# Local attention: values projected per token in place of folded value-output weights

## The diff under test

The values of a unit are projected (`values`, two matmuls of 512 columns), kept as tokens by 1024 (VN), and a copy shifted down by one window (VS) is made by DMA. The mixing becomes small matmuls, for each pair of heads, window and head, in quarters of the array, whose output is 1024 features by tokens in two PSUM banks (kept in OTL). The output projection takes 8 matmuls of 128 rows with Wo. Folding the weights, turning the tokens and their copies go away, and the orders on TensorE change with them.

```diff
-                def turn_x(g, back):
-
-                    pe.wait_ge(s_prod.sem, s_prod.at(g, back))
-                    pe.wait_ge(s_square.sem, s_square.at(g, SQUARED[back]))
-                    c0 = PAD + g % TILES * P - back * WIN
-                    pe.transpose(UP[back][:, SPARE], ZA[:, c0:c0 + P], ident[:, :]).then_inc(s_xturned.sem, 1)
+                def values(g, c):
+
+                    l, t = divmod(g, TILES)
+                    pe.wait_ge(s_wv[l % 2].sem, 16 * (l // 2 + 1))
+                    pe.wait_ge(s_prod.sem, s_prod.at(g, c))
+                    pe.wait_ge(s_square.sem, s_square.at(g, SQUARED[c]))
+                    pe.matmul(UP[c][:, :], ZA[:, cols(t)], WV[l % 2][:, c * 512:c * 512 + 512], start=True, stop=True).then_inc(s_vproj.sem, 1)
...
-                    r = rows(wl)
-                    pe.matmul(HEAD[i][:, :], XK[g % 2][r, 1 - wp, :], PT[r, :, wp * DH:(wp + 1) * DH], start=True, stop=True).then_inc(s_heads.sem, turns_done(g, i))
...
+                def heads(g):
+
+                    pe.wait_ge(s_pkept.sem, s_pkept.at(g))
+                    for kept in s_vkept:
+                        pe.wait_ge(kept.sem, kept.at(g))
+                    pe.wait_ge(s_vshift[g % 2].sem, shifted(g))
+                    for pr in range(PAIRS):
+                        for wp in range(2):
+                            v = (VS, VN)[wp][g % 2]
+                            for wl in range(2):
+                                if 2 * wl + wp in windows(g % TILES):
+                                    for e in range(2):
+                                        m = pe.matmul(HEAD[wl][rows(e), pr * DH + wp * WIN:pr * DH + wp * WIN + WIN], v[rows(wl), pr * P + e * DH:pr * P + e * DH + DH], PT[rows(wl), pr, wp * DH + e * WIN:wp * DH + e * WIN + WIN], start=True, stop=True, tile_position=(wl * DH, e * DH))
+                                    if pr == PAIRS - 1 and wp == 1:
+                                        m.then_inc(s_heads.sem, 1)
...
-                    for h in range(first, last + 1):
-                        m = pe.matmul(MISC[:, part(t, Y)], WU[l % 2][:, h, :], YS[:, h, part(t)], start=h == 0, stop=h == HEADS - 1)
...
+                    for pr in range(PAIRS):
+                        m = pe.matmul(MISC[:, part(t, Y)], WO[l % 2][:, pr, :], OTL[:, pr, part(t)], start=pr == 0, stop=pr == PAIRS - 1)
...
-                def vo(l, both):
...
-                    for i in range(4):
-                        for q in both:
-                            pr = 4 * (q // 2) + i
-                            m = pe.matmul(vo_bank(l, q)[:, i * P:(i + 1) * P], WVT[rows(q % 2), pr, :], WO[rows(q % 2), pr, :], start=True, stop=True)
...
                     if here(k - 2) and k < TOTAL:
-                        attn_out(k - 2, last=7)
+                        attn_out(k - 2)
                     if here(k - 1):
                         scores(k - 1, 0)
                         scores(k - 1, 1)
-                    if here(k - 2) and k < TOTAL:
-                        attn_out(k - 2, first=8)
...
                     if here(k):
+                        values(k, 0)
                         front(k, 2)
                         front(k, 3)
-                        turn_x(k, 0)
-                        turn_x(k, 1)
...
                     if here(k):
+                        values(k, 1)
                         turn_qk(k, 1)
-                    for i in turns(k - 1):
-                        heads(k - 1, i)
+                    if here(k - 1):
+                        heads(k - 1)
...
-                def keep_x(g):
-                    act.wait_ge(s_xturned.sem, s_xturned.at(g, 0))
-                    act.activation(XK[g % 2][:, 0, :], UP[0][:, SPARE], ACT.Copy).then_inc(s_xkept[0].sem, 1)
+                def keep_v(g):
+                    act.wait_ge(s_vproj.sem, s_vproj.at(g, 0))
...
+                    act.activation(VN[g % 2][:, 0:512], UP[0][:, :], ACT.Copy).then_inc(s_vkept[0].sem, 1)
...
-                    act.activation(YS[:, :, w * WIN:(w + 1) * WIN], HEAD[i][:, :].rearrange('p (h q) -> p h q', h=HEADS), ACT.Copy).then_inc(s_hkept[0].sem, 2 if i == 2 and 0 not in turns(g) else 1)
+                def keep_mix(g, wl):
...
+                    act.activation(OTL[:, :, wl * DH + n0:wl * DH + DH], HEAD[wl][:, :].rearrange('p (r n) -> p r n', r=PAIRS)[:, :, n0:DH], ACT.Copy).then_inc(s_okept.sem, 1)
...
-                def keep_vo(l, q):
-                    dve.wait_ge(s_vo.sem, s_vo.at(l, q))
-                    dve.tensor_copy(WU[l % 2][:, 8 * (q // 2) + q % 2:8 * (q // 2) + 8:2, :], vo_bank(l, q)[:, :].rearrange('p (h e) -> p h e', h=4)).then_inc(s_vokept.sem, 1)
...
-                    dve.tensor_copy(YS[:, :, w * WIN:(w + 1) * WIN], HEAD[1][:, :].rearrange('p (h q) -> p h q', h=HEADS)).then_inc(s_hkept[1].sem, 1)
...
-                    dve.tensor_copy(XK[g % 2][:, 1, :], UP[1][:, SPARE]).then_inc(s_xkept[1].sem, 1)
+                def keep_v(g):
+                    dve.wait_ge(s_vproj.sem, s_vproj.at(g, 1))
...
+                    dve.tensor_copy(VN[g % 2][:, 512:INNER], UP[1][:, :]).then_inc(s_vkept[1].sem, 1)
...
+                    sp.dma_start(VS[k % 2][WIN:P, :], VN[k % 2][0:P - WIN, :]).then_inc(s_vshift[k % 2].sem, 16)
+                    if k % TILES:
+                        sp.dma_start(VS[k % 2][0:WIN, :], VN[(k - 1) % 2][P - WIN:P, :]).then_inc(s_vshift[k % 2].sem, 16)
```

More of the change, by code:

```diff
@@ L59, in at, with build @@
         return max(0, unit * self.per + n + 1)
-def build(nc, x, mask, wq, wk, wv, wr, band, past, rot, scales, wqk, wvt, wo, lng, lnb, w1, b1, w2, b2, out):
+def build(nc, x, mask, wq, wk, wv, wr, band, past, rot, scales, wqk, wvl, wo, lng, lnb, w1, b1, w2, b2, out):
     with ExitStack() as keep:
@@ L85, in build @@
         QSC = sb('QSC', [P, DEPTH, 2, DH])
-        WVT = sb('WVT', [P, PAIRS, E])
-        WO = sb('WO', [P, PAIRS, E])
+        WV = [sb(f'WV{i}', [E, INNER]) for i in range(2)]
+        WO = [sb(f'WO{i}', [P, PAIRS, E]) for i in range(2)]
         W1S = [sb(f'W1S{i}', [E, 2 * FF]) for i in range(2)]
@@ L106, in build @@
         s_wqk = [sig(f's_wqk_{i}') for i in range(2)]
-        s_vo_in = sig('s_vo_in')
+        s_wv = [sig(f's_wv_{i}') for i in range(2)]
+        s_wo = [sig(f's_wo_{i}') for i in range(2)]
         s_w1 = [sig(f's_w1_{i}') for i in range(2)]
@@ L119, in load_vo @@
         def load_vo(sp, l):
-            sp.dma_start(WVT[:, :, :], wvt[l]).then_inc(s_vo_in.sem, 16)
-            sp.dma_start(WO[:, :, :], wo[l].rearrange('(c p) e -> p c e', p=P)).then_inc(s_vo_in.sem, 16)
+            sp.dma_start(WV[l % 2][:, :], wvl[l]).then_inc(s_wv[l % 2].sem, 16)
+            sp.dma_start(WO[l % 2][:, :, :], wo[l].rearrange('(c p) e -> p c e', p=P)).then_inc(s_wo[l % 2].sem, 16)
         def newton(dve, guess, v, done, unit, step):
@@ L142, in build @@
         QL = sb('QL', [P, PAIRS, P])
-        XK = [sb(f'XK{i}', [P, 2, E]) for i in range(2)]
-        WU0 = sb('WU0', [E, HEADS, E])
+        VN0 = sb('VN0', [P, INNER])
+        VS0 = sb('VS0', [P, INNER])
         B1L = [sb(f'B1L{i}', [P, 2 * len(FFC)]) for i in range(2)]
@@ L176, in build @@
             KL = [KL0, sbl('KL1', [P, PAIRS, FRAME])]
-            WU = [WU0, sbl('WU1', [E, HEADS, E])]
+            VN = [VN0, sbl('VN1', [P, INNER])]
+            VS = [VS0, sbl('VS1', [P, INNER])]
             PL = sbl('PL', [P, 2, 512])
@@ L182, in build @@
             PT = sbl('PT', [P, PAIRS, P])
-            YS = sbl('YS', [E, HEADS, P])
+            OTL = sbl('OTL', [P, PAIRS, P])
             XNF = sbl('XNF', [E, P])
@@ L246, in build @@
         s_pkept = sig('s_pkept', 2)
[L247 to L250, removed]
+        s_vproj = sig('s_vproj', 2)
+        s_vkept = [sig(f's_vkept{c}') for c in range(2)]
+        s_vshift = [sig(f's_vshift{i}') for i in range(2)]
+        s_heads = sig('s_heads', 2)
+        s_okept = sig('s_okept', 2)
         s_y = sig('s_y')
@@ L295, in build @@
         MISC = bank[7]
-        P_TURN, HEAD = (TURN[2], TURN[1]), (TURN[2], TURN[1], TURN[0], SCORE[0])
+        P_TURN, HEAD = (TURN[2], TURN[1]), (TURN[2], TURN[1])
         def qk_bank(g, c):
-            return TURN[(0, 0, 2, 1)[c] if g else (0, 1, 2, 0)[c]]
+            return TURN[(0, 0, 0, 2)[c] if g else (0, 1, 2, 0)[c]]
         Y, CENTRED, VAR, SPARE = CHUNK = [slice(i * P, (i + 1) * P) for i in range(4)]
@@ L324, in windows, with shifted, bias_bank @@
             return range(skip(t) // WIN, P // WIN)
-        IN_TURN = (0, 2, 1, 3)
         SQUARED = (1, 0, 2, 3)
[L330 to L344, removed]
+        def shifted(g):
+            return 16 * sum(2 if j % TILES else 1 for j in range(g % 2, g + 1, 2))
+        def bias_bank(l):
+            return SCORE[0] if l else MISC
         def rows(up):
             return slice(up * DH, (up + 1) * DH)
-        def vo_parts(k):
-            l, t = k // TILES + 1, k % TILES
-            return (l, (2 * t - 2, 2 * t - 1)) if t and l < DEPTH else (l, ())
```

(122 more changed lines are left out.)

24 lines of the change are left out of this document (removed).

## The program it belongs to

```python
q, k, v = jnp.split(x @ Wqkv, 3, -1)          # x: tokens x 128, v: tokens x 1024
# q and k are normalised, scaled and rotated
sim = jnp.einsum('bhwie,bhwje->bhwij', bq, bk2) * QK_SCALE
attn = jax.nn.softmax(jnp.where(mask, -big, sim), -1)
out = jnp.einsum('bhwij,bhwje->bhwie', attn, bv2)   # bv2: this window and the one before
x = out.reshape(b, n, 1024) @ Wo + x
```

## Where the time went without the edit

| | before |
|---|---|
| median of 3 runs | 527.3 us (509.57 to 529.52) |
| profiled execution, its own time | 510.33 us |
| span of the profile | 508.1 us (cores 503.8 to 508.1) |
| PE busy | 470.2 us, 93% |
| DVE busy | 388.0 us, 76% |
| ACT busy | 288.6 us, 57% |
| POOL busy | 288.3 us, 57% |
| PE in the chain that ended last | 75% of the span |

### Profiler output for the unedited kernel

How to read it: one execution, slowest core, us unless ns; L and a number is a source line. 1 busy time by engine, 2 the same in 40 slices (tenths; PEclk the granted TensorE clock), 3 DMA queues, 4 the chain that set the end, 5 groups by cost and what they waited for, 6 DMA issues and landing times.

```text
span 508.1 us, 13588 instructions; the slowest of 8 cores (503.8 to 508.1 us)
## 1 busy us (share of the span) xinstructions
PE 470.2 (93%) x5059; PEld 343.4 (68%) x5059; DVE 388.0 (76%) x880; ACT 288.6 (57%) x634; POOL 288.3 (57%) x438
## 2 busy tenths in 40 slices
PE   7799999999698999999999999998999999989886
PEld 5356766776465776677776786776766767767656
DVE  2544567667488998988988998988989989889623
ACT  2455656455343746747657557557467476575443
POOL 2232343333767865776767766777657767667300
PEclk9999999999999999999999999999999999999979
DMA  7950000020000030032001230030200300000000
GB/s 181 284 186 5 2 0 3 1 83 2 1 1 1 2 86 1 1 127 69 17 3 61 65 85 3 2 124 3 85 1 2 126 2 3 2 1 2 6 1 12
DMA packets 15300, 20.87 MB, mean 41 GB/s; under 512 B 1408, under 2 KB 11908, under 8 KB 14468
## 3 DMA queue, kind: packets, MB, share of 16 engines
q1 hardware_dynamic: 15236, 20.00, 13.0%
HBM read 19.82 MB, written 0.18 MB: 39 GB/s over the span
## 4 chain that ended last, share of the span: by engine, by line
PE 75%; POOL 7%; issue 6%; ACT 5%; SPq 3%; DVE 2%; DMA 1%; POOLq 0%; DVEq 0%; ACTq 0%
PE bank L721 13%; PE bank L643 12%; PE bank L689 7%; PE bank L664 6%; PE bank L711 5%; PE bank L602 4%; PE bank L578 4%; PE bank L587 4%; PE bank L695 3%; POOL T L424 3%; PE bank L787 3%; PE bank L797 3%; PE bank L745 2%; PE bank L682 2%; PE bank L761 2%
## 5 line engine op out<-in xcount | busy, mean ns | idle before, releaser
L417 POOL TENSOR_TENSOR T<-T 128x512 f32<-128x512 f32 x72 | 91.8, 1275 | 60.1 <-DVE T L1115 59.1
L424 POOL TENSOR_TENSOR T<-T,RN 128x512 f32<-128x512 f32 x72 | 74.2, 1042 | 6.5
L721 PEld LDWEIGHTS bank<-YS,WU 128*128 128x128 f32 x576 | 68.3, 192 | 11.7 <-issue 10.1
L721 PE MATMUL bank<-YS,WU 128*128 128x128 f32 (+1 forms) x576 | 71.5, 278 | 2.2 <-issue 2.2
L643 PE MATMUL bank<-WQK,ZA 128*128 128x512 f32 x144 | 69.5, 604 | 0.0
L476 POOL TENSOR_SCALAR PR<-PR,RI 128x512 f32<-128x512 f32 x48 | 32.6, 692 | 61.1 <-DVE RI L1239 60.9
L910 ACT ACTIVATE SQ<-bank 128x512 f32<-128x512 f32 x72 | 42.7, 598 | 37.7 <-PE bank L643 37.5
L1114 DVE TENSOR_TENSOR T<-bank,TABL 128x512 f32<-128x512 f32 x72 | 49.6, 689 | 16.3 <-PE bank L643 8.5
L664 PE MATMUL bank<-ident,T 128*128 128x128 f32 x288 | 45.5, 281 | 12.5 <-POOL T L424 7.1
L941 ACT ACTIVATE PR<-PR,NM 128x512 f32<-128x512 f32 x48 | 34.4, 716 | 37.3 <-DVE NM L1264 37.3
L1115 DVE TENSOR_TENSOR T<-bank,TABL 128x512 f32<-128x512 f32 x72 | 49.0, 681 | 0.0
(11 more groups left out here) (123 smaller groups left out, 916.8 us busy)
## 6 DMA issues: line engine op xcount, KB each, us to landing
WQK<-wqk_dram SPq DMA_DIRECT2D x6, 1024.0 KB, 5.5
WVT<-wvt_dram SPq DMA_DIRECT2D x6, 512.0 KB, 4.1
WO<-wo_dram SPq DMA_DIRECT2D x6, 512.0 KB, 5.3
W1S<-w_dram SPq DMA_DIRECT2D x6, 341.0 KB, 6.3
MASK<-mask_dram SPq DMA_DIRECT2D x3, 256.0 KB, 10.0
W2S<-w_dram SPq DMA_DIRECT2D x6, 114.0 KB
WR<-attn_Wr_dram SPq DMA_DIRECT2D x1, 512.0 KB, 12.4
W<-attn_Wk_dram SPq DMA_DIRECT2D x1, 384.0 KB, 7.6
```

The lines of the kernel that those rows point to most:

```text
L417: pool.tensor_tensor(t1, t1, t2[:, :, ::-1, :], ALU.add).then_inc(s_rot.sem, 1)
L424: pool.tensor_tensor(t1, t1, r, ALU.mult).then_inc(s_scaled.sem, 1)
L721: m = pe.matmul(MISC[:, part(t, Y)], WU[l % 2][:, h, :], YS[:, h, part(t)], start=h == 0, stop=h == HEADS - 1)
```

## A guess before measuring

TensorE was taken to set the local stage's pace, VectorE following at about nine tenths. 92 + 4 - 34.7 - 51 gave about 10 us less: from 510.3 us to 500 us, range 489 to 518.

## Measured

Run time went up by 1.6%.

The kernel became slower. The changed kernel has a ratio of 1.0159 to the kernel before (95% interval 1.008 to 1.0237); timed again on another occasion it has 1.0158 (1.0102 to 1.0214), 518.6 us against 510.07 us, medians. The profiled execution took 518.25 us, its span is 516.1 us. (Some of the first comparison's executions had one die at a lower clock on both sides, which is why its medians, 533.45 and 519.31 us, lie higher; the ratios leave them out.)

What follows compares the result with a forecast made beforehand.

Steps and rivals of the forecast that it cites:

- 560 us as the way to the other side: Mixing on TensorE: quarter-array weight loads don't overlap, 54 ns each, 114 us; kernel about 560 us; slower by over 2%: 0.17.
- All on the engine that sets the end: Local stage: about 92 us of removed work all lies on TensorE, which sets the pace, busy nearly all the time.
- 92 us removed: TensorE: half the output projection 35.8, wide mixing 37.4, turns of tokens 6.8, folding of weights 11.6 us.
- 86 us added: TensorE: 36 value projections, 34.7 us, and 2112 small mixing matmuls, 51 us.
- a saving counts only as far as VectorE gets lighter: Local stage: VectorE follows TensorE at about nine tenths; it loses 10.3 us of copies of folded weights.
- The small matmuls at 24 ns apiece, 51 us: Mixing on TensorE: 2112 small instructions in quarters of the array, taken at 24 ns each, 51 us.
- The value projections at 0.96 us each: TensorE: 36 added projections of 512 columns at 69.5/72 us each, 34.7 us.
- swaps a 512-column copy for another, so it doesn't stop this gain: VectorE: one 512-column copy replaces another, 10.3 us of weight copies go; it would cap only a larger gain.
- The removed waits, 4 to 5 us: TensorE: most of the 5.2 us of waits before the wide mixing matmuls goes, 4 to 5 us.
- The shift by DMA "should hide": Values shifted by one window go by DMA a slot ahead of their use, so the shift should hide.

## Review

### Why the prediction was wrong

It gave 500 us, 10 us less than before, and named 560 us as the way to the other side. The kernel took about 518 us, 1.6% more. The time lies just outside the range of 489 to 518 us, and the direction was wrong.

The main cause: the work taken from TensorE lay beside chains over VectorE, ScalarE and GpSimd that are as long, and of the work added one piece came onto such a chain. The first part of a slot, from the projection of k to the second transposition (turn) of the probabilities, keeps its 11.41 us when TensorE loses work there: with 25 us of matmuls left out of it in the kernel before, the time did not move (ratio 1.0024). In the second part, from there to the next slot, one of the two new value projections delays the turn of k, from which VectorE and then GpSimd go on to the last turn of the slot: with this one 512-column projection moved into the first part, the changed kernel took 9.5 us less. Even so it was only level with the kernel before (ratio 0.9972, 0.9941 to 1.0002): what TensorE was spared paid nothing.

In one slot, by the starts of the instructions, TensorE lost 5.1 us of work (1.9 of output projection, 0.2 of turned tokens, 1.9 of wide mixing, 1.1 of folding) and got 3.8 (two projections in 1.8, the small mixing matmuls in 2.0), and the slot became 0.70 us longer.

Point by point:

- "All on the engine that sets the end", and so 92 us removed minus 86 us added are 10 us with the waits. This is the step that failed. TensorE was busy 93% of the time, but in the first 11.41 us of a slot it only happened to be as long as the chain beside it; 1.86 us of output projection a slot were taken from there. The folding of weights, 1.10 us in the slots that had it, lay in the second part and paid nothing either: in such a slot of the changed kernel TensorE waits 1.28 us for GpSimd in its place, and with the projection moved as above the second part is still 7.89 us against 7.92. TensorE's busy time did fall, by 5.0 us, and its idle time rose by 13.0. The prediction did say that a saving counts only as far as VectorE gets lighter, but it weighed VectorE's total and not its place, and GpSimd, which has 32% of the chain that ended last against 7% before, not at all.
- The small matmuls at 24 ns apiece, 51 us. Too dear by 20 us: 128 of them start between 293.31 and 295.20 us, 14.7 ns each, 31 us in all. Their weights have 64 columns in quarters of the array; the nearest row with 64 columns over all rows had 54 ns. The Trainium skill, "TensorE: Matmul & The Clock Gate", section "LDWEIGHTS (loading the stationary operand)", gives about columns / 1.2 ns, by which 64 columns would take 53 ns, an estimate; the 54 ns (20.7 us over 384 loads) agree with it; and "TensorEngine Tiling (Array Packing)", section "Key Properties", says that different tiles load weights and multiply in parallel, which the 14.7 ns bear out. By those sentences four tiles would give 13 ns each, an estimate, close to what was measured. So the feared 560 us was far off. With 31 us in place of 51 the prediction's own sum would have been 30 us less, still further from what came; that the time lies so near the edge of the range is luck, one error having hidden part of the other.
- The value projections at 0.96 us each: right to within a tenth (0.97 and 0.86 us to the next start; two of them in 1.82 us when issued together). Their place was not weighed. One of the two stands behind the turn of the probabilities and ahead of the turn of k, on which VectorE waits.
- VectorE "swaps a 512-column copy for another, so it doesn't stop this gain". The busy time did fall, by 18.7 us, but the copies stand in different places: the old one behind the last product of q, the new one ahead of it, on the way over GpSimd to the last turn. Cutting it to a quarter shortened the slot by 0.40 us; the kernel took 3.1 us less, though the intervals of the two times overlap.
- The removed waits, 4 to 5 us. Those for the probabilities went from 5.2 us to 1.3, but in one slot 1.28 us for GpSimd's last scaling and 0.49 us for its normalising of the probabilities came new.
- The shift by DMA "should hide". In the steady slots it does, their length is the same without it. The kernel without the 30 copies took 3.6 us less, with intervals that just overlap, so it is likely not free. Without it 0.9% of the 1.6% still stood; it is not the main cause.

How the 8.0 us of the spans are made up: 14 slots took 8.5 us more, about 1.3 us of them in one TensorE gap while weights arrive; start and end are 0.5 us less together. Behind that 0.5 stand two larger terms: the first slot began 3.4 us earlier (115.8 instead of 119.2 us), and the first three slots took 63.5 instead of 59.5 us, in a stretch in which the granted clock was lower (last section); what costs the time there was not isolated. What remains open besides is the way in which the DMAs would cost their 3.6 us, and what the kernel would take with the copy and the projection both moved, which wasn't tried.

### What to carry to other kernels

A saving is worth something only between the two waits in which it lies: cut a periodic pipeline at the instructions that others release, and ask of each part who sets its length, before summing anything over the whole time. When TensorE is busy nine tenths and its rows show hardly a wait, a second chain may be just as long beside it; taking work from TensorE then gains nothing, and adding work in the wrong place still costs. When new work replaces old, put it where the old work stood, or where TensorE waits; here the same projection cost 9.5 us more in one place than in another.

### What the hardware showed unexpectedly

- 64x64 tiles with 32 moving columns took 14.7 ns per instruction with its weight load; the scores, 64x32 tiles with 64 moving columns, 128 records in 2.07 us, took 16.1 ns. Half the moving columns and double the columns of weights made next to no difference between these two.
- In the changed kernel TensorE stood still for 2.17 us amid the scores with no wait shown, while a layer's weights arrived (the DMA engines were busy to 82% from 346 to 349 us), and in the kernel with the projection moved for 4.75 us:

```profile
348.80 0.43 PE L674 MATMUL bank<-KL,QL 64*32 64x64 f32 x16 [2.17 <-issue]
```

```profile
343.36 0.65 PE L674 MATMUL bank<-KL,QL 64*32 64x64 f32 x16 [4.75 <-issue]
```

  Every core has this gap: 1.73 to 3.93 us in two traces of the changed kernel, 1.35 to 4.75 with the projection moved, 1.06 to 2.15 without the shift by DMA, and at most 1.38 us in the kernel before. The changed kernel has 53 packets in the instruction queue where the kernel before had 42, and 6595 TensorE instructions instead of 5059. That instructions come late behind weights and shifted values is a guess from this, not shown.
- The granted clock from 120 to 160 us, where the dense stage hands over to the local one and TensorE waits for GpSimd for up to 3.5 us at a time (2.7 before), was 0.96 to 1.00 before and 0.87 to 0.91 after, a mix of the 1.2 and 2.4 GHz levels. From 160 to 480 us it is 0.99 to 1.00 in both. What the lower clock cost was not measured.
